# Attention's projections with two rotation buffers and one pass of statistics, and the second unit's peaks made in step 0

**Trace summary.** How to read it: one execution, slowest core, us unless ns; L and a number is a source line. 1 busy time by engine, 2 the same in 40 slices (tenths; PEclk the granted TensorE clock), 3 DMA queues, 4 the chain that set the end, 5 groups by cost and what they waited for, 6 DMA issues and landing times.

```text
span 879.6 us, 19166 instructions
## 1 busy us (share of the span) xinstructions
PE 669.6 (76%) x5374; PEld 465.0 (53%) x5374; DVE 528.8 (60%) x1542; ACT 426.4 (48%) x908; POOL 371.3 (42%) x438
## 2 busy tenths in 40 slices
PE   1993888887941799992454999999997930899990
PEld 0430333324730799992231665656654730899990
DVE  6537999994463366553658677777713552466554
ACT  4224777775310365661553256665667310455650
POOL 6200899996277254542642021000005276345551
PEclk9997899998975799996577599999997965899996
DMA  7979999902011222215226111111002011222215
GB/s 211 330 220 226 225 227 217 212 12 72 0 43 52 64 74 71 71 53 151 55 91 237 33 51 42 38 37 36 19 1 73 7 39 51 71 74 71 73 48 153
DMA packets 87531, 84.32 MB, mean 96 GB/s; under 512 B 12065, under 2 KB 76697, under 8 KB 87193
## 3 DMA queue, kind: packets, MB, share of 16 engines
q1 hardware_dynamic: 81816, 71.73, 32.3%
q0 software_dynamic: 5632, 11.58, 4.0%
HBM read 37.95 MB, written 45.33 MB: 95 GB/s over the span
## 4 chain that ended last, share of the span: by engine, by line
PE 35%; POOL 6%; DVE 4%; issue 3%; ACT 3%; DMA 1%; SPq 0%; POOLq 0%; DVEq 0%; ACTq 0%
PE bank L617 6%; PE bank L626 6%; PE bank L1755 5%; PE bank L1694 4%; POOL xrows L384 3%; PE bank L1697 3%; PE bank L1731 2%; PE bank L1724 2%; PE bank L1728 2%; PE bank L1831 1%; PE bank L1766 1%; DVE X L232 1%; PE bank L1839 1%; PE bank L610 1%; POOL t_ln_rs L214 1%
## 5 line engine op out<-in xcount | busy, mean ns | idle before, releaser
L1573 DVE TENSOR_REDUCE t_peak<-bank 128x1 f32<-128x512 f32 (+2 forms) x192 | 107.3, 598 | 37.3 <-PE bank L1697 36.4
L774 POOL TENSOR_TENSOR UN<-work 128x512 f32<-128x512 f32 x64 | 82.3, 1299 | 71.7 <-DVE work L958 71.7
L420 ACT ACTIVATE m_dx_tiles<-bank,m_e_b1all 128x128 f32<-128x128 f32 x224 | 63.8, 368 | 60.6 <-PE bank L617 60.6
L420 ACT ACTIVATE t_v_tiles<-bank,t_e_b1all 128x128 f32<-128x128 f32 x224 | 63.9, 368 | 60.1 <-PE bank L617 60.1
L958 DVE TENSOR_TENSOR_SCAN work<-bank,work 128x512 f32<-128x512 f32 x64 | 76.8, 1217 | 7.6 <-POOL UN L774 7.0
L1081 PE MATMUL bank<-UN,ident 128*128 128x512 f32 x128 | 70.0, 628 | 14.7 <-POOL UN L774 14.2
L392 POOL DMA_INDIRECT results<-m_XC,m_e_to_row x56 | 53.6, 958 | 64.0 <-DVE m_XC L534 62.7
L392 POOL DMA_INDIRECT results<-t_A,t_e_to_row x56 | 53.7, 958 | 63.5 <-DVE t_A L534 62.3
L524 DVE COPY UN<-w1all 128x512 f32 x112 | 48.0, 428 | 41.2 <-PE bank L617 34.6
L1360 POOL COPY t_tabs<-t_v_tiles 128x128 f32 (+1 forms) x16 | 4.7, 296 | 158.4 <-PE bank L1755 155.1
L617 PE MATMUL bank<-m_XC,UN 128*128 128x128 f32 x448 | 60.9, 281 | 0.0
(11 more groups left out here) (316 smaller groups left out, 1545.0 us busy)
## 6 DMA issues: line engine op xcount, KB each, us to landing
xrows<-m_nothing SPq DMA_DIRECT2D x25, 1032.0 KB, 19.4
w1all<-in_e_w SPq DMA_DIRECT2D x6, 1024.0 KB, 12.5
work<-results SPq DMA_DIRECT2D x16, 256.0 KB, 4.5
m_dx_tiles<-xrows SPq DMA_DIRECT2D x56, 64.5 KB, 1.9
t_v_tiles<-xrows SPq DMA_DIRECT2D x56, 64.5 KB, 1.8
t_tabs<-stacks SPq DMA_DIRECT2D x32, 96.0 KB, 2.2
work<-stacks SPq DMA_DIRECT2D x32, 96.0 KB, 2.1
m_tabs<-in_e_b SPq DMA_DIRECT2D x1, 1536.0 KB, 6.2
```

What stands on the lines that cost most here:

```text
L420: ins = act.activation(e.hid[:, mp, f * P:f * P + P], core.tiles(2 + mp)[:, f, :], ACT.Gelu, bias=row(e.b1all, x)[:, f:f + 1])
L774: g.tensor_tensor(hc[:, k % 4, :], h[:, k % 2, :], c_sb[:, k % 2, :], ALU.mult).then_inc(hc_ready, 1)
L1573: v.tensor_reduce(peak[p][:, qt, a, ss[0]:ss[-1] + 1], bank[:, ACROSS[a], 0:len(ss) * w].rearrange("p (j n) -> p j n", n=w), AX_X, ALU.max ...
```

**Timings so far.**

| | us |
|---|---|
| median of 3 runs | 882.92 (879.12 to 883.43) |
| the profiled execution, its time | 881.48 |
| the profiled execution, its span | 879.6 |
| busy in the span: TensorE, VectorE, ScalarE, GpSimd | 669.6, 528.8, 426.4, 371.3 |
| mean granted TensorE clock | 0.877 of full |

**Computes.**

```python
def _L0_attn_b_ref(x, ln1_g, ln1_b, Wqkv, bqkv, Wo, bo, ln2_g, ln2_b, W1, b1, W2, b2):
    B, S, D = x.shape                       # 4, 512, 128; 16 heads of 8
    normed = _layer_norm(x, ln1_g, ln1_b)
    qkv = (normed @ Wqkv + bqkv).reshape(B, S, 3, H, hd)
    q, k, v = ...                           # each (B, H, S, hd)
    q = q * cos + _rotate_half(q) * sin
    k = k * cos + _rotate_half(k) * sin
    scores = jnp.einsum('bhqd,bhkd->bhqk', q, k) / math.sqrt(hd)
    scores = jnp.where(causal[None, None], -jnp.inf, scores)
    attn = jax.nn.softmax(scores, axis=-1)
    attn_out = jnp.einsum('bhqk,bhkd->bhqd', attn, v)
    x = x + attn_out @ Wo + bo
    h = _layer_norm(x, ln2_g, ln2_b)
    return x + jax.nn.gelu(h @ W1 + b1, approximate=False) @ W2 + b2

x = L0_attn_a_x
x = x + _L0_attn_a_ref(_layernorm(x), ...)  # Mamba block
x = x + _L0_ffn_ref(_layernorm(x), ...)     # 24 experts, top 2
x = x + _L0_attn_b_ref(_layernorm(x), ...)  # attention block
x = x + _L0_ffn_ref(_layernorm(x), ...)     # the same experts again
```

**Modification.**

- `ln_1` no longer reads `XB`: its mean and variance are those of `ln_0`, and its scale comes from 1 / sqrt(var (1 + EPS) + EPS^2), which is both normalisations in one. It is applied to `X`. `ln_0` itself, for the residual, is worked out later.
- `side` and `turnedqk` exist twice, the second pair in the space of `hT[1]`; `keep_parts` and `take_apart` are cut in two halves, and the halves of block b-1 stand between the rotation steps of block b.
- GpSimd's memsets move behind its last product with cos; `set_leads` moves from GpSimd to ScalarE, in the Mamba program too.
- The peaks of unit 1 are made in step 0, ahead of those of unit 2, and no longer in `prepare`. VectorE's step 0 then reads 24 peak banks, the other steps 12.

```diff
-    def __init__(self, st, name):
-        self.stats = st.sb(name + "_stats", [P, NT, 6])
-        self.mv = st.sb(name + "_mv", [P, NT, 2])
+    def __init__(self, st, name, of=None):
+        self.again = of is not None
+        self.stats = of.stats if of else st.sb(name + "_stats", [P, NT, 6])
+        self.mv = of.mv if of else st.sb(name + "_mv", [P, NT, 2])
         self.ve = st.sb(name + "_ve", [P, NT])
...
-        self.stats_done = st.sem(name + "_stats_done")
-        self.mean_var_ready = st.sem(name + "_mean_var_ready")
+        self.stats_done = of.stats_done if of else st.sem(name + "_stats_done")
+        self.mean_var_ready = of.mean_var_ready if of else st.sem(name + "_mean_var_ready")
         self.var_eps_ready = st.sem(name + "_var_eps_ready")
...
-    g.tensor_scalar(ln.ve[:, c], ln.mv[:, c, 1], EPS, None, ALU.add).then_inc(ln.var_eps_ready, 1)
+    if ln.again:
+        g.tensor_scalar(ln.ve[:, c], ln.mv[:, c, 1], 1.0 + EPS, EPS * EPS, ALU.mult, ALU.add).then_inc(ln.var_eps_ready, 1)
+    else:
+        g.tensor_scalar(ln.ve[:, c], ln.mv[:, c, 1], EPS, None, ALU.add).then_inc(ln.var_eps_ready, 1)
...
         def _(act):
+            st.set_leads(act)
...
-    side, turnedqk = ropes[:, 0:2, :], ropes[:, 2:4, :]
+    side, turnedqk = ([x[:, 2 * i:2 * i + 2, :] for x in (ropes, hT[1])] for i in range(2))
...
-    ln_0, ln_1, ln_2, ln_next = (Norm(st, n) for n in ("ln_0", "ln_1", "ln_2", "ln_next"))
+    ln_0, ln_2, ln_next = (Norm(st, n) for n in ("ln_0", "ln_2", "ln_next"))
+    ln_1 = Norm(st, "ln_1", of=ln_0)
...
 @block.gpsimd
-            st.set_leads(g)
+            def times_cos(b):
+                g.wait_ge(qk_ready, LEAD + 2 * b + 2)
+                if b == 1:
+                    g.wait_ge(added[1], NT)
+                for x in range(2):
+                    g.wait_ge(rope_ready, LEAD + 2 * b + x - 3)
+                    g.tensor_tensor(side[b % 2][:, x, :], qk[:, x, :], cos[:], ALU.mult).then_inc(cos_ready, 1)
+            norm_pool(g, core, ln_1, 0)
+            norm_pool(g, core, ln_1, 1)
+            norm_pool(g, core, ln_1, 2)
+            g.wait_ge(rope_in, 16 * 3)
+            times_cos(0)
+            norm_pool(g, core, ln_1, 3)
+            times_cos(1)
+            norm_pool(g, core, ln_0, 0)
+            norm_pool(g, core, ln_0, 1)
+            times_cos(2)
+            norm_pool(g, core, ln_0, 2)
+            norm_pool(g, core, ln_0, 3)
+            times_cos(3)
             for p in range(2):
                 g.memset(shift[p][:], 0.0).then_inc(low_set, 1)
                 g.memset(va[p][:], 0.0).then_inc(va_set, 1)
             g.wait_ge(va_set, 2)
             for p in range(2):
                 g.memset(va[p][:, :, :, HD:HD + 1], 1.0).then_inc(va_set, 1)
-
-            def times_cos(b):
-                g.wait_ge(qk_ready, LEAD + 2 * b + 2)
-                for x in range(2):
-                    g.wait_ge(rope_ready, LEAD + 2 * b + x - 1)
-                    g.tensor_tensor(side[:, x, :], qk[:, x, :], cos[:], ALU.mult).then_inc(cos_ready, 1)
-
-            norm_pool(g, core, ln_0, 0)
-            norm_pool(g, core, ln_0, 1)
-            norm_pool(g, core, ln_1, 0)
-            norm_pool(g, core, ln_0, 2)
-            norm_pool(g, core, ln_1, 1)
-            norm_pool(g, core, ln_0, 3)
-            g.wait_ge(rope_in, 16 * 3)
-            times_cos(0)
-            norm_pool(g, core, ln_1, 2)
-            times_cos(1)
-            norm_pool(g, core, ln_1, 3)
-            times_cos(2)
-            times_cos(3)
...
+            g.wait_ge(ln_0.normed, NT)
...
-            def keep_parts(b):
+            def keep_parts(b, n):
                 for x in range(2):
                     k = 2 * b + x
-                    act.wait_ge(rope_ready, LEAD + k + 1)
-                    if b >= 2:
-                        act.wait_ge(part_out[x][b % 2], 16 * PLACED)
-                    act.activation(part[b % 2][x][0], turnedqk[:, x, :], ACT.Identity).then_inc(part_copied, 1)
-                    act.wait_ge(rest_ready, k + 1)
-                    act.activation(part[b % 2][x][1], turnedqk[:, x, :], ACT.Identity).then_inc(part_copied, 1)
-
-            norm_scalar(act, ln_0, X, XB, 0)
-            norm_scalar(act, ln_0, X, XB, 1)
-            norm_scalar(act, ln_1, XB, UN, 0)
-            norm_scalar(act, ln_0, X, XB, 2)
+                    if n == 0:
+                        act.wait_ge(rope_ready, LEAD + k + 1)
+                        if b >= 2:
+                            act.wait_ge(part_out[x][b % 2], 16 * PLACED)
+                    else:
+                        act.wait_ge(rest_ready, k + 1)
+                    act.activation(part[b % 2][x][n], turnedqk[b % 2][:, x, :], ACT.Identity).then_inc(part_copied[n], 1)
+            norm_scalar(act, ln_1, X, UN, 0)
             act.wait_ge(qkv_in, 16 * 3)
             keep_uT(0)
-            norm_scalar(act, ln_1, XB, UN, 1)
+            norm_scalar(act, ln_1, X, UN, 1)
             keep_qk(0)
-            norm_scalar(act, ln_0, X, XB, 3)
+            norm_scalar(act, ln_1, X, UN, 2)
             keep_uT(1)
-            norm_scalar(act, ln_1, XB, UN, 2)
             keep_qk(1)
-            keep_parts(0)
-            norm_scalar(act, ln_1, XB, UN, 3)
+            keep_parts(0, 0)
             keep_uT(2)
+            norm_scalar(act, ln_1, X, UN, 3)
+            keep_parts(0, 1)
             keep_qk(2)
-            keep_parts(1)
+            keep_parts(1, 0)
             keep_uT(3)
+            keep_parts(1, 1)
             keep_qk(3)
-            keep_parts(2)
-            keep_parts(3)
+            keep_parts(2, 0)
+            keep_parts(2, 1)
+            keep_parts(3, 0)
+            keep_parts(3, 1)
+            for b in range(NB):
+                norm_scalar(act, ln_0, X, XB, b)
             act.preload_act_table(ACT.Exp)
...
-            def again(b):
-                v.wait_ge(ln_0.normed, b * TT + TT)
-                norm_stats(v, ln_1, XB, b)
-
             def times_sin(b):
                 v.wait_ge(v_ready, LEAD + b + 1)
                 v.tensor_tensor(V[:, b * TT:b * TT + TT, :], core.tiles(6),
                                 bv[:].unsqueeze(1).to_broadcast([P, TT, D]), ALU.add).then_inc(v_kept, 1)
                 for x in range(2):
-                    k = 2 * b + x
-                    v.wait_ge(rot_ready, LEAD + k + 1)
-                    if b >= 1:
-                        v.wait_ge(part_ready[x], b)
-                    v.tensor_tensor(turnedqk[:, x, :], core.bank[:, ROT[x], :], sin[:], ALU.mult).then_inc(sin_ready, 1)
-
-            def take_apart(b):
+                    v.wait_ge(rot_ready, LEAD + 2 * b + x + 1)
+                    if b >= 2:
+                        v.wait_ge(part_ready[x], b - 1)
+                    v.tensor_tensor(turnedqk[b % 2][:, x, :], core.bank[:, ROT[x], :], sin[:], ALU.mult).then_inc(sin_ready, 1)
+            def rotate(b):
                 for x in range(2):
-                    k = 2 * b + x
+                    t, k = turnedqk[b % 2][:, x, :], 2 * b + x
                     v.wait_ge(sin_ready, LEAD + k + 1)
                     v.wait_ge(cos_ready, LEAD + k + 1)
-                    v.tensor_tensor(turnedqk[:, x, :], turnedqk[:, x, :], side[:, x, :], ALU.add).then_inc(rope_ready, 1)
-
+                    v.tensor_tensor(t, t, side[b % 2][:, x, :], ALU.add).then_inc(rope_ready, 1)
+            def take_first(b):
                 for x in range(2):
-                    k = 2 * b + x
-                    v.wait_ge(part_copied, 2 * k + 1)
-                    v.tensor_tensor(turnedqk[:, x, :], turnedqk[:, x, :], part[b % 2][x][0], ALU.subtract).then_inc(rest_ready, 1)
-                    v.wait_ge(part_copied, 2 * k + 2)
-                    v.tensor_tensor(part[b % 2][x][2], turnedqk[:, x, :], part[b % 2][x][1], ALU.subtract).then_inc(part_ready[x], 1)
-
-            join(0)
-            join(1)
-            again(0)
-            join(2)
-            again(1)
-            join(3)
-            again(2)
+                    t = turnedqk[b % 2][:, x, :]
+                    v.wait_ge(part_copied[0], 2 * b + x + 1)
+                    v.tensor_tensor(t, t, part[b % 2][x][0], ALU.subtract).then_inc(rest_ready, 1)
+            def take_second(b):
+                for x in range(2):
+                    v.wait_ge(part_copied[1], 2 * b + x + 1)
+                    v.tensor_tensor(part[b % 2][x][2], turnedqk[b % 2][:, x, :], part[b % 2][x][1],
+                                    ALU.subtract).then_inc(part_ready[x], 1)
+            for b in range(NB):
+                join(b)
             v.wait_ge(qkv_in, 16 * 3)
             v.wait_ge(rope_in, 16 * 3)
             times_sin(0)
-            again(3)
-            take_apart(0)
+            rotate(0)
             for b in range(1, NB):
                 times_sin(b)
-                take_apart(b)
+                take_first(b - 1)
+                rotate(b)
+                take_second(b - 1)
+            take_first(NB - 1)
```

(28 more changed lines are left out.)

**Predicted.** The kernel was taken to wait on a chain passing from engine to engine, no engine full. An earlier rotation end, normalisation included, 20 us, plus peaks 1 us, made 21 us: 862 us, range 853 to 873.

**Effect.** Change in run time: -1.6%.

| | before | after |
|---|---|---|
| median of 4 runs, us | 881.64 (879.12 to 883.43) | 867.36 (865.60 to 868.92) |
| ratio, with 95% interval | | 0.9839 (0.9804 to 0.9875) |
| span of the profiled execution, us | 879.6 | 863.6 |
| attention's first work on VectorE starts | 412.11 | 411.44 |
| last part of the rotation ends | 478.64 | 455.05 |

One execution of the kernel before, at 1406.98 us, was disturbed and is left out of all comparisons.

A forecast was written before the change was run, and what follows sets the result against it.

The forecast's parts named there:

- First normalisation: Start of attention, block 0: one normalisation remains before TensorE's transposes, so they start near 420 instead of 427.39, 7 us earlier.
- Rotations: Attention's projections: two buffers give 7.5 us a block, end near 458 instead of 478.6, 20 us earlier including the normalisation.
- Peaks: Unit 1's peaks moved into step 0: about 8 us saved ahead of first scores, nearly the same cost inside; net gain 1 us.
- Nothing of it given back, since all that follows merely shifts: Code behind the changed stretch: the whole 21 us gain is kept, since later work only starts earlier.
- The strongest way to the other side: Step 0 starves TensorE, its clock returns late, and GpSimd keeps the rotation's old pace: 890 us; slower by over 0.5%, chance 0.03.
- The late clock behind a starved TensorE: Sweep: step 0 starves TensorE long enough that its granted clock of 1.00 comes back late for several units; part of 890 us.

**Why the prediction was right in its time and direction, and wrong about the peaks.**

Forecast were 862 us (853 to 873) from 882.92; measured 867.36 from 881.64. The main cause of the gain is the earlier end of attention's projections. With that part of the change alone (unit 1's peaks left in front of the sweep) the kernel took 857.79 us against 879.97, 22 us less; the move of the peaks takes 7 to 10 us of it back. That the time came so near to the forecast is in part luck: the front gained 3.6 us more than the forecast 20, and the peaks lost 7.2 us where a gain of 1 us was forecast.

**First normalisation: held.** Forecast: transposes near 420 instead of 427.39, since one normalisation stands in the chain and not two, and GpSimd starts with it. They start at 419.20. With GpSimd's memsets put back in front they start at 421.67 and the rotation ends 2.7 us later. With one pair of buffers and everything else changed the last part ends at 465.08 instead of 478.64, so this group is worth 13.6 us. How much of it is the single pass of statistics was not measured alone.

**Rotations: the size held, the engine that sets the pace did not.** Forecast: VectorE through its joins at 427, blocks of 7.5 us worked out from VectorE's own work, the end near 458, a gain of 20 us in all. Measured: V of block 0 at 425.68, the end at 455.05, a gain of 23.6 us. With a single pair of buffers the end was at 465.08: the second pair, with the order that goes with it, takes out the waits in which VectorE stood until ScalarE had copied a part, which ScalarE did only behind its work on the next block's q and k. With these waits gone GpSimd sets the pace: from 425.48 to 448.79 the chain of waits lies on it nearly throughout, and it is busy 21.7 of these 23.3 us. Three stretches of its small normalisation operations between the products with cos (428.07 to 430.77, 433.31 to 438.77, 442.25 to 447.58) make up 13.5 us of that. What moving them behind the products would bring was not tried.

**Peaks: the step that failed.** Forecast: unit 1's peaks leave 8 us in front and cost nearly the same in step 0, "Net gain: 1 us". Both terms were mis-sized. In front 5.9 us were gained: I took all the time from the shift at 488.0 to the last read of unit 1's peaks, 496.7, as held back by them, but the first scores started at 495.64, and turning and copying the shift takes its time in any case (from the shift's end to the first scores 1.4 us in the changed kernel). In step 0 the price was 13.1 us: I took 24 reads of 0.6 us plus gaps, 17 us against the 10 of a later unit; from its first scores to the second unit's it took 24.85 us (466.18 to 491.03), where it had taken 11.74. The sum is a loss of 7.2 us. Moved alone, on the old projections, the peaks cost 9.7 us by the medians and 8.4 by the ratio, and with the new ones 9.6 and 7.5 us. The forecast counted each engine's work and not that the work could no longer overlap:
- TensorE needed something to do while VectorE and ScalarE made unit 0's shift, and unit 1's peaks were that. Now it stands 1.62 + 0.69 us there.
- All peaks pass through two banks in turn. In step 0 each engine keeps its program's order: VectorE waits while TensorE is at scores and outputs (3.35, 2.41, 2.56 us), and TensorE waits with the next peaks, and the scores behind them, while VectorE reads a bank (0.78 us ahead of 468.85 and again ahead of 481.80). Over the same 40 us TensorE is busy 33.5 us with the move and 37.4 without it, 3.9 us less.
- As far as the runs show it, the clock has the smaller share. In the changed kernel full clock came at about 489, with the peaks in front at about 480. Three other kernels with the peaks in step 0 had full clock for some 7 us in its middle, and their step 0 took 22.8 to 22.9 us; two more had half clock nearly throughout, as the changed kernel had, and took 25.1 and 25.3. So 7 us of full clock are worth about 2 us there, and 11 of the 13.1 us remained; the step 0 of 11.74 us in the kernel before had itself run about half at half clock. No run held full clock through the whole of step 0. Nor does clock ahead of it help: ten unread matmuls that held it at 1.00 up to about 460, and sixteen up to about 467, did not shorten the stretch from the last part to the first reciprocal (43.7 and 46.3 us against 43.1).

**"Nothing of it given back, since all that follows merely shifts": held** behind the first reciprocal, 365.4 us against 365.0. The same code took 362.1 to 363.4 us in five other kernels, in which the clock fell later at the end of attention, so an agreement to 0.4 us is better than such a comparison can promise.

**The strongest way to the other side** (890 us) named two things. GpSimd, with two normalisations between its products, was to set the rotation's pace: it does. Its windows are nearly full:

```profile
430.00:440.00 10.00, 9.49 (x38) 5.10 (x37) 8.72 (x14) 8.25 (x16) 9.27 (x13) 1.00 0.28 95
440.00:450.00 10.00, 2.97 (x13) 1.49 (x11) 8.62 (x11) 4.17 (x8) 9.35 (x13) 0.90 0.69 249
```

(9.27 and 9.35 are GpSimd, 8.72 and 8.62 VectorE.) The pace was yet faster than before, 24.5 us from V of block 1 to the last part instead of 29.6, and not as slow as the rival had it. The late clock behind a starved TensorE came as named, but small: full clock came 9 us later than with the peaks in front, and in the kernel with the peaks moved alone, where the sweep's first units ran at 0.50, the stretch to the first reciprocal behind step 0 was 3.1 us longer.

**What to carry to other kernels.**

Work that stands in front of a loop may be the cover of a latency: before moving it, look for what each engine does in the time between the last producer and the first consumer (here a shift that passes VectorE, TensorE and ScalarE), and leave the cover there. A chain in which two engines hand one tile back and forth can gain by a second buffer at most the waits within a tile, until the next engine sets the pace: VectorE's waits for ScalarE's copies summed to 12 us over four blocks with one pair of buffers, 10 us were gained, and GpSimd then set the pace. The idle brackets show such a sum ahead of time. A full clock that comes in the middle of a starved stretch and falls again before the busy one is no gain: here it brought 2 us and cost 3. Price a merged stage by its chain of hand-overs over the banks that it has, not by the sum of the busier engine's work.

**What the runs showed of the hardware.**

TensorE's granted clock stayed at 0.50 (1.2 GHz) in the kernel before for stretches in which it was busy nearly throughout: 488 to 498 has 9.49 of 10 us busy at 0.50, and only at about 502 did it rise.

```profile
488.00:498.00 10.00, 9.49 (x68) 5.89 (x66) 7.30 (x14) 1.23 (x2) 0.00 (x0) 0.50 0.00 0
498.00:508.00 10.00, 10.00 (x133) 6.50 (x129) 6.21 (x14) 5.08 (x6) 0.00 (x0) 0.80 0.15 41
```

VectorE and GpSimd slowed each other where both read SBUF. In the changed kernel two subtractions of VectorE take 2.36 us together while GpSimd multiplies, and two others 1.28 us beside operations of 4 elements on GpSimd; GpSimd's two products take 3.44 us then and 2.50 us while VectorE reads a bank of PSUM:

```profile
438.68 2.36 DVE L1556 TENSOR_TENSOR work<-work 128x512 f32<-128x512 f32 x2
...
433.28 1.28 DVE L1556 TENSOR_TENSOR t_A<-t_A,t_front 128x512 f32<-128x512 f32 x2
...
438.72 3.44 POOL L1341 TENSOR_TENSOR t_A<-t_front,t_turn_odd 128x512 f32<-128x512 f32 x2
...
430.73 2.50 POOL L1341 TENSOR_TENSOR work<-t_front,t_turn_odd 128x512 f32<-128x512 f32 x2
```

The Trainium skill, "SBUF — State Buffer", section "Who interferes with whom", says that a VectorE instruction with two SBUF inputs contends with a GpSimd instruction that reads SBUF, while one with at most one SBUF input outside the two-port modes does not. The trace agrees: 2.36 us against 1.28 for the subtractions, and 3.44 us for the products beside them against 2.50 beside reads of PSUM.
